# Cross attention's context, projection weights, statistics and first tile of X prepared in the tail of self-attention

## The chip, the cores and the metric

The kernel runs on one core of a Trainium2 chip. Its time is the device time of one launch in microseconds (us). The engines are TensorE (PE; its weight loads are PEld), VectorE (DVE), ScalarE (ACT), GpSimd (POOL) and SyncE (SP, which here only issues transfers). Each engine runs its own list of instructions in the order in which it was written and waits on semaphores for the others.

## The reference

One decoder layer on x (16 batches of 64 tokens, 512 wide), in three steps, each added to x:

```python
x = x + self_attention(layernorm(x))        # 32 heads, latent keys and values too, w_o and w_lo
x = x + cross_attention(layernorm(x), ctx)  # below
x = x + ffn(layernorm(x))                   # fp8 and int4 rounding

def cross_attention(q, k, ...):             # per batch: 64 channels, 512 columns; k = v = ctx
    qh = softmax(einsum('bcn,oc->bon', q, Wq), axis=-2) * SCALE   # 8 heads of 64
    kh = softmax(einsum('bcn,oc->bon', k, Wk), axis=-1)
    vh = einsum('bcn,oc->bon', v, Wv)
    out = einsum('bhde,bhdn->bhen', einsum('bhdn,bhen->bhde', kh, vh), qh)
    out = einsum('bcn,oc->bon', out, Wo) + bo
    return out / norm(out, axis=1) * g * 8
```

## The kernel before

The program is a row of phases, each a block of five instruction lists: `attention_phase`, `cross_phase`, `weight_phase` (statistics and quantisation for the feed-forward step) and `feed_forward_phase`. A block ends when every engine has finished its list; then all go on to the next block. X stays on the chip in eight tiles of 128 tokens; a tile holds two batches of 64.

**The tail of self-attention.** After the last head, PE makes eight output tiles (`out_tile(1, t)`, 24 matmuls of 512 columns each) into two banks in turn, and DVE adds each to X (`x_add`, L577). PE waits before tile t for the addition of tile t-2. Between them lie one last unit of the feed-forward weights (`unit_scales`, `unit_round`, `unit_product`, `unit_high`, `unit_low`) and its store by POOL. The order of the tiles (`token_tile`) is 0, 2, 4, 6, 1, 3, 5, 7.

**Cross attention.** 32-bit numbers are fed to PE as an fp16 high part (made by ACT) and an fp16 low part (what is left, made by POOL or DVE). Of a batch, the high part lies on one half of the 128 partitions and the low part on the other. The buffers are `x_w` for the split weights Wq and Wk, `x_CS` for the split context (16 batches; ACT's `context_high(n)`, then POOL's `context_low(n)`), `x_XS` for the split normalised X (`normed` on DVE, `x_high` on ACT, `x_low` on DVE). In the block's prologue SP issues the loads of the weights, of the eight tiles of context, of Wv and Wo, of the bias and the gain, of a constant and of `ct`, the transposed context. DVE takes the statistics of the eight tiles of X (L88, L95, L97), ACT the square root, and batch 0 goes through: `k_proj(0, j)` and `q_proj(0, i)` on PE, `k_max` (L1177, L1178) and `q_shift` (L1184, L1185) on DVE, `k_exp` and `q_exp` on ACT. Between the last `k_max` and the first `q_shift` DVE turns the gain into `x_g` (L1214), for which it waits until four small loads have landed (`small_loaded`). Then a loop runs over pairs of batches; its first and last passes are written out, the six between are a loop of the hardware. A pass computes batches n and n+1 while it projects the next one. In the first pass ACT and POOL make the remaining context parts between their other work.

Each row of DVE's list in the loop is one of a fixed order, so what delays one delays all behind it. POOL also divides by the sums of the softmax (`norm`, L1120), and from batch 3 on issues gathers.

## Time and profile before

| | us |
|---|---|
| median of 3 runs (lowest, highest) | 1631.99 (1627.57, 1633.78) |
| the profiled execution's own time | 1632.21 |
| its span in the trace | 1630.3 |
| busy over the span: PE, DVE, ACT, POOL | 1441.0, 1318.9, 808.5, 317.3 |
| last addition of self-attention begins | 1052.68 |
| cross attention's first transfer is issued | 1053.66 |
| the next block's first transfer is issued | 1337.47 |

The span is that of the instructions; the time of the execution has 1.91 us more around it. A time in the text is counted from the start of the span.

### The profile page before, as it was taken

How to read it: one execution, taken by the hardware profiler on the slowest of the kernel's cores; microseconds unless marked ns; L12 is line 12 of the kernel's file. 1: busy time of each engine (PE TensorE's matmuls, PEld its weight loads, DVE VectorE, ACT ScalarE, POOL GpSimd, SP SyncE). 2: the span in 40 equal slices, each digit the busy share in tenths (PEclk: the TensorE clock that was granted, in tenths of full speed). 3: DMA queues.
4: the chain of work that ended last, by engine and by line, in shares of the span. 5: the costliest groups of instructions: out<-in, count | busy, mean ns of one | idle time of the engine just before them, and what ended most of it. 6: DMA issues, size and time to landing. Idle time of an engine off the chain costs nothing. (4 is left out here: it accounts for less than half of the span.)

```text
span 1630.3 us, 33623 instructions
## 1 busy us (share of the span) xinstructions
PE 1441.0 (88%) x13927; PEld 902.8 (55%) x13927; DVE 1318.9 (81%) x1893; ACT 808.5 (50%) x1322; POOL 317.3 (19%) x281
## 2 busy tenths in 40 slices
PE   5787899999999999999999996868888887997577
PEld 3555556656666666666566563334544566664233
DVE  5697987987987987987987886288889876776995
ACT  3565564554555555655655642067766745221221
POOL 2011220220220220220230221035334332121000
PEclk9999999999999999999999998979999999999798
DMA  5111311311211210220210200120111113000000
GB/s 179 46 33 39 108 38 37 104 40 45 94 50 35 93 58 27 90 65 17 93 56 17 79 23 19 33 60 20 48 34 45 34 55 120 0 0 0 6 20 26
DMA packets 82350, 80.96 MB, mean 50 GB/s; under 512 B 15728, under 2 KB 63600, under 8 KB 82224
## 3 DMA queue, kind: packets, MB, share of 16 engines
q1 hardware_dynamic: 72768, 54.29, 11.0%
q0 software_dynamic: 9312, 24.66, 4.9%
q8 instruction: 99, 1.62, 0.4%
q14 instruction: 27, 0.22, 0.0%
q10 hardware_dynamic: 144, 0.16, 0.0%
HBM read 66.45 MB, written 12.65 MB: 49 GB/s over the span
## 5 line engine op out<-in xcount | busy, mean ns | idle before, releaser
L724 PE MATMUL OB<-o,aT 128*128 128x512 f16 x1536 | 339.9, 382 | 11.7 <-DVE o L507 11.7
L724 PEld LDWEIGHTS OB<-o,aT 128*128 128x128 f16 x1536 | 150.3, 98 | 197.1 <-issue 12.8
L724 PE MATMUL PJ<-w,XT 128*128 128x128 f16 x3072 | 185.9, 221 | 6.2 <-ACT lk_swap L378 6.2
L724 PEld LDWEIGHTS PJ<-w,XT 128*128 128x128 f16 x3072 | 180.6, 99 | 15.5 <-ACT lk_swap L378 8.7
L724 PE MATMUL PJ<-XT,w 128*128 128x512 f16 x768 | 172.9, 382 | 1.3 <-ACT lv L378 0.7
L378 ACT ACTIVATE lv<-PJ 128x512 f16<-128x512 f32 x64 | 38.2, 597 | 198.4 <-PE PJ L724 198.4
L367 POOL DMA_DIRECT2D scratch<-unit x22 | 12.7, 583 | 572.1 <-DVE unit L617 572.1
L724 PEld LDWEIGHTS PJ<-XT,w 128*128 128x128 f16 x768 | 73.7, 98 | 86.9 <-issue 4.0
L2035 PE MATMUL f_YB<-wd_ffn,f_hT 128*128 128x512 f16 (+1 forms) x264 | 69.2, 428 | 23.3 <-DVE f_hT L1948 23.3
L1120 POOL TENSOR_TENSOR x_qs<-x_qs,x_qsum 128x1024 f32<-128x1024 f32 x32 | 60.9, 1902 | 146.6 <-DVE x_qsum L1195 146.6
L659 DVE TENSOR_REDUCE k_raw<-s_sb 128x16 f32<-128x1024 f32 x32 | 39.0, 1220 | 51.4 <-ACT s_sb L469 51.4
L378 ACT ACTIVATE q_swap<-PJ 64x512 f32<-64x512 f32 x128 | 75.8, 592 | 1.5
L378 ACT ACTIVATE lk_swap<-PJ 64x512 f32<-64x512 f32 x128 | 75.8, 592 | 1.5
L577 DVE SCALAR_TENSOR_TENSOR X<-OB,X 128x512 f32<-128x512 f32 x64 | 43.8, 684 | 38.1 <-PE OB L724 38.1
L378 ACT ACTIVATE q_raw<-PJ 128x512 f32<-128x512 f32 x64 | 38.4, 599 | 68.3 <-PE PJ L724 68.1
L650 DVE TENSOR_TENSOR s_sb<-S,const 128x512 f32<-128x512 f32 x64 | 41.1, 684 | 36.2 <-PE S L848 36.2
L1322 PE MATMUL x_KB<-x_CS,x_w 128*128 (+1 forms) x128 | 38.2, 415 | 33.2 <-ACT x_ek L1030 23.3
L848 PE MATMUL S<-keys,qT 128*64 128x128 f32 x1024 | 64.1, 279 | 3.4 <-DVE aT L507 3.4
L2008 PE MATMUL f_GA<-w_ffn,f_A 128*128 128x344 f16 x384 | 62.8, 314 | 3.9 <-DVEq L1841 2.5
L848 PEld LDWEIGHTS S<-keys,qT 128*64 128x64 f32 x1024 | 56.3, 138 | 16.7 <-issue 13.7
L2035 PEld LDWEIGHTS f_YB<-wd_ffn,f_hT 128*128 128x128 f16 (+1 forms) x264 | 27.8, 108 | 62.9 <-DVE f_hT L1948 25.5
L2008 PE MATMUL f_UA<-w_ffn,f_A 128*128 128x344 f16 x384 | 61.2, 309 | 0.0
(263 smaller groups left out, 3049.1 us busy)
## 6 DMA issues: line engine op xcount, KB each, us to landing
w_raw<-w_q SPq DMA_DIRECT2D x32, 256.0 KB, 2.7
w_raw<-w_lv SPq DMA_DIRECT2D x32, 256.0 KB, 3.7
o_raw<-w_o SPq DMA_DIRECT2D x8, 1024.0 KB, 5.8
o_raw<-w_lo SPq DMA_DIRECT2D x8, 1024.0 KB, 9.0
scratch<-unit POOLq DMA_DIRECT2D x20, 256.0 KB, 2.7
p_down<-scratch_d SPq DMA_DIRECT2D x4, 688.0 KB, 7.1
X<-x SPq DMA_DIRECT2D x8, 256.0 KB, 4.9
kv_raw<-w_k SPq DMA_DIRECT2D x8, 256.0 KB, 4.3
```

The source lines that it names most:

```text
L367: pool.dma_start(scratch[u][r, :], unit16[0:d.n, u].rearrange("p a k -> p (a k)")).then_inc(u_stored, 16)
L378: return nc.scalar.activation(dst, src, ACT.Copy, scale=scale)
L577: nc.vector.scalar_tensor_tensor(X[:, t, :], OB[tile % 2][:, :], 1 / WS, X[:, t, :], ALU.mult, ALU.add).then_inc(x_added, 1)
L650: own.mark(nc.vector.tensor_tensor(s_sb[:, NT * kind:NT * kind + NT, :], S[:, kind::2, :], mask[:, 0:NT, :], ALU.add))
L659: own.link(nc.vector.tensor_reduce(rsum[:, :], s_sb[:, :, :], AX.X, ALU.add))
L724: last = nc.tensor.matmul(out, lhs(a), rhs(b), start=(n == 0), stop=(n == 3 * len(pairs) - 1))
L848: ins = nc.tensor.matmul(S[64 * s:64 * s + 64, 2 * t:2 * t + 2, :], qT[:, par, c], both[:, :, c], start=True, stop=True)
L1120: nc.gpsimd.tensor_tensor(v3, v3, r3, ALU.mult).then_inc(s["q_normed"], 1)
L1322: ins = nc.tensor.matmul(KB[j % 2][:, :], w16[:, 1, a, j * P:(j + 1) * P], mov, start=(a == 0), stop=(a == 1))
L2008: ins = nc.tensor.matmul(bank[:, 0:CW], A16[:, a, k, bass.ts(t, P)], w16[:, m, b, k, c * CW:(c + 1) * CW], start=(k == 0 and q == 0), stop ...
L2035: ins = nc.tensor.matmul(YB[:, :], hT[0:n, a, i, :], wd16[0:n, b, i, :], start=(i == 0 and q == 0), stop=(i == FT - 1 and q == 2))
```

## The change

Cross attention's buffers are no longer its own. Three rooms are made for the whole program: `room_whole` holds self-attention's XT, then the context, then a buffer of the feed-forward step; `room_four` holds four of self-attention's head buffers, then `x_CS`, then A16; `room_down` holds self-attention's output weights, the key and value weights and one half of LQ, then `x_XS`, `x_w` and `x_xn`, then the down weights. The raw projection weights lie in `kv_raw`, the statistics where the cosine and sine tables were.

What moves into the tail of self-attention: SP's loads of Wq and Wk (after the last use of `kv_raw`) and of the context (after the last projection); on ACT the high parts of the weights and of all 16 batches of context, a square root for the even tiles and the high part of batches 0 and 1 of X; on POOL the 16 low parts of the context, before the last store; on DVE the low part of the weights, the statistics of seven tiles (one behind each addition but the last), the aggregation of the even tiles, the reciprocal, tile 0 of the normalised X and its low part. In cross attention there stay the statistics of tile 7 and the aggregation, square root and reciprocal of the odd tiles. SP's order there changes too.

```diff
+def half_statistics(chain, nc, st, mv, rs, odd):
+    chain.wait()
+    for t in range(odd, NT, 2):
+        chain.mark(nc.vector.bn_aggr(mv[:, t, :], st[:, t, :]))
+    chain.wait()
+    return nc.vector.tensor_scalar(rs[:, odd::2], mv[:, odd::2, 1], EPS, None, ALU.add)
...
@@ attention_phase, sync @@
+            sp.wait_ge(kv_hi, 2 * ITERS)
+            sp.wait_ge(kv_lo, 2 * ITERS)
+            for q, src in enumerate((x_WqT, x_WkT)):
+                for r in range(2):
+                    sp.dma_start(xa.w_raw[64 * r:64 * r + 64, q, :], src).then_inc(xs["wqk_loaded"], 16)
+            sp.wait_ge(pj_full, ITERS * PJ_BODY + PJ_PRO - 10)
+            for t in range(NT):
+                sp.dma_start(xa.ctx_raw[:, t, :], ctx_in[t * P:(t + 1) * P, :]).then_inc(x_loaded[t], 16)
...
@@ gpsimd @@
+            def context_low(n):
+                t, r = divmod(n, 2)
+                a, b = slice(64 * r, 64 * r + 64), slice(64 - 64 * r, 128 - 64 * r)
+                pool.wait_ge(xs["cs_hi"], n + 1)
+                nc.gpsimd.tensor_tensor(xa.CS[b, n, :], xa.ctx_raw[a, t, :], xa.CS[a, n, :], ALU.subtract)\
+                    .then_inc(xs["cs_lo"], 1)
+                pool.wait_ge(xs["cs_lo"], n + 1)
...
             for p in range(len(PAIRS)):
+                if p == len(PAIRS) - 1:
+                    pool.wait_ge(u_in, 16 * sum(q.loads for q in PAIRS))
+                    for n in range(BATCH):
+                        context_low(n)
                 store(p)
...
@@ scalar @@
+            act.wait_ge(xs["wqk_loaded"], 64)
+            hi_of(xa.w16[:, :, 0, :], xa.w_raw[:, :, :]).then_inc(xs["wqk_hi"], 1)
+            act.wait_ge(q_roped, HEADS)
+            act.wait_ge(lk_roped, HEADS)
+            for n in range(BATCH):
+                t, r = divmod(n, 2)
+                c = slice(64 * r, 64 * r + 64)
+                act.wait_ge(x_loaded[t], 32)
+                hi_of(xa.CS[c, n, :], xa.ctx_raw[c, t, :], 1.0).then_inc(xs["cs_hi"], 1)
             unit_round(HEADS // 2)
             unit_high(HEADS // 2)
+            act.wait_ge(xs["var_ready"], 1)
+            nc.scalar.activation(xa.rs[:, 0::2], xa.rs[:, 0::2], ACT.Sqrt).then_inc(xs["root_ready"], 1)
+            act.wait_ge(xs["xn_ready"], 1)
+            for r in range(2):
+                c = slice(64 * r, 64 * r + 64)
+                hi_of(xa.XS[c, r, :], xa.xn[c, :], 1.0).then_inc(xs["xs_hi"], 1)
...
@@ vector @@
             o_low(2 * ITERS - 1)
+            dve.wait_ge(xs["wqk_hi"], 1)
+            lo_of(xa.w16[:, :, 1, :], xa.w_raw[:, :, :], xa.w16[:, :, 0, :], WS).then_inc(xs["wqk_lo"], 1)
             for t in range(NT):
...
                 x_add(t, out_before(ITERS, 0) + t)
+                if t == NT - 1:
+                    break
+                dve.wait_ge(x_added, out_before(ITERS, 0) + t + 1)
+                own.mark(layernorm_tile(nc, X, xa.st, token_tile(t)))
+                if t == 4:
+                    half_statistics(own, nc, xa.st, xa.mv, xa.rs, 0).then_inc(xs["var_ready"], 1)
+                if t == 5:
+                    dve.wait_ge(xs["root_ready"], 1)
+                    own.link(nc.vector.reciprocal(xa.rs[:, 0::2], xa.rs[:, 0::2]))
+                    nc.vector.tensor_scalar(xa.xn, X[:, 0, :], xa.mv[:, 0, 0:1], xa.rs[:, 0:1],
+                                            ALU.subtract, ALU.mult).then_inc(xs["xn_ready"], 1)
+                if t == 6:
+                    dve.wait_ge(xs["xn_ready"], 1)
+                    for r in range(2):
+                        a, b = slice(64 * r, 64 * r + 64), slice(64 - 64 * r, 128 - 64 * r)
+                        dve.wait_ge(xs["xs_hi"], r + 1)
+                        nc.vector.tensor_tensor(xa.XS[b, r, :], xa.xn[a, :], xa.XS[a, r, :], ALU.subtract)\
+                            .then_inc(xs["xs_lo"], 1)
...
@@ cross_phase, scalar @@
             for j in range(JT):
-                if j == 2:
-                    x_high(0)
                 k_exp(0, 0, j)
...
             copy(U[:, :], GB[:, :]).then_inc(s["u_ready"], 1)
-            context_high(2)
-            context_high(3)
...
-                    if first:
-                        for m in range(6 * par + 4, 6 * par + 7):
-                            context_high(m)
                     if par and not first and not last:
                         square(it - 1)
...
-                    if first:
-                        for m in range(6 * par + 7, 6 * par + 10):
-                            context_high(m)
...
@@ gpsimd @@
             for i in range(4):
                 norm(1 + i // 2, 1 - i // 2, i % 2)
-                pool.wait_ge(s["q_normed"], 3 + i)
-                for n in range(3 * i + 4, 3 * i + 7):
-                    context_low(n)
```

Line numbers of the changed kernel differ from those of the profile; the engines' lists name a tensor by the room that it lies in.

**DVE at the head of cross attention.** Before:

```order
L88 BN_STATS x_st<-X 128x6 x3
L1200 SCALAR_TENSOR_TENSOR x_w<-x_wraw,x_w 128x2x512 [waits x_wqk_hi]
L88 BN_STATS x_st<-X 128x6 x5
L95 BN_AGGR x_mv<-x_st 128x2 [waits x_own]
L95 BN_AGGR x_mv<-x_st 128x2 x7
L97 TENSOR_SCALAR x_rs<-x_mv 128x8 [waits x_own]
L1177 TENSOR_REDUCE x_kmax<-x_KB 128x1 [waits x_k_full]
```

After, where `const` is the place of the statistics:

```order
L88 BN_STATS const<-X 128x6
L104 BN_AGGR const<-const 128x2 [waits x_own]
L104 BN_AGGR const<-const 128x2 x3
L106 TENSOR_SCALAR const<-const 128x4 [waits x_own]
L1209 TENSOR_REDUCE x_kmax<-x_KB 128x1 [waits x_k_full]
```

The statistics of seven tiles, four aggregations and the low part of the weights are gone from ahead of the first `x_kmax`.

**DVE from the reciprocal to the gain**, some rows further on in the same list. Before:

```order
L1207 RECIPROCAL x_rs<-x_rs 128x8 [waits x_root_ready]
L1162 TENSOR_SCALAR x_xn<-X,x_mv,x_rs 128x512 [waits x_own]
L1177 TENSOR_REDUCE x_kmax<-x_KB 128x1 [waits x_k_full]
L1178 TENSOR_SCALAR x_knmax<-x_kmax 128x1 [waits x_own]
L1177 TENSOR_REDUCE x_kmax<-x_KB 128x1 [waits x_k_full]
L1178 TENSOR_SCALAR x_knmax<-x_kmax 128x1 [waits x_own]
L1170 TENSOR_TENSOR x_XS<-x_xn,x_XS 64x512 [waits x_xs_hi,x_xn_ready]
L1170 TENSOR_TENSOR x_XS<-x_xn,x_XS 64x512 [waits x_xs_hi]
L1214 TENSOR_SCALAR x_g<-x_graw 128x1 [waits x_small_loaded]
```

After, with the first row of `q_shift` behind it:

```order
L1234 RECIPROCAL const<-const 128x4 [waits x_root_ready]
L1209 TENSOR_REDUCE x_kmax<-x_KB 128x1 [waits x_k_full,x_own]
L1210 TENSOR_SCALAR x_knmax<-x_kmax 128x1 [waits x_own]
L1209 TENSOR_REDUCE x_kmax<-x_KB 128x1 [waits x_k_full]
L1210 TENSOR_SCALAR x_knmax<-x_kmax 128x1 [waits x_own]
L1239 TENSOR_SCALAR x_g<-x_graw 128x1 [waits x_small_loaded]
L1216 TENSOR_REDUCE x_qmax<-x_QB 128x8 [waits x_q_full,x_own]
```

Tile 0 of the normalised X and its two low parts are gone, so that the row that waits for `x_small_loaded` comes right behind the last `x_knmax`.

**SP's queue at the head of cross attention.** Before, from the loads of Wk on:

```order
L976 DMA x_wraw<-x_Wk 64x512
L977 DMA x_wraw<-x_Wk 64x512
L979 DMA x_ctx<-ctx 128x512
L981 DMA x_wv<-x_Wv 64x8x64
L982 DMA x_wo<-x_Wo 64x8x64
L979 DMA x_ctx<-ctx 128x512 x7
L984 DMA x_bias<-x_bo 64x1
L985 DMA x_graw<-x_g 64x1
L984 DMA x_bias<-x_bo 64x1
L985 DMA x_graw<-x_g 64x1
L987 DMA x_const<-shape_constants 128x160
L991 DMA x_ct<-ctxT 128x4x64 x2
```

After:

```order
L1051 DMA x_wv<-x_Wv 64x8x64
L1052 DMA x_wo<-x_Wo 64x8x64
L1056 DMA x_ct<-ctxT 128x4x64
L1060 DMA x_bias<-x_bo 64x1
L1061 DMA x_graw<-x_g 64x1
L1060 DMA x_bias<-x_bo 64x1
L1061 DMA x_graw<-x_g 64x1
L1063 DMA x_const<-shape_constants 128x160
L1056 DMA x_ct<-ctxT 128x4x64
```

Four loads of weights and eight of context are gone, and one of `ct` stands ahead of the four small loads of bias and gain.

## Rows read from the trace of the kernel before

**Rows 1.** Windows; length, busy by engine, PEclk, DMA share, GB/s

```profile
1050.00:1100.00 50.00, 28.84 (x149) 13.85 (x146) 38.05 (x74) 28.41 (x51) 15.30 (x11) 0.76 0.23 68
1150.00:1200.00 50.00, 42.31 (x236) 22.23 (x234) 46.30 (x88) 34.60 (x69) 17.99 (x14) 0.94 0.18 50
1196.00:1200.00 4.00, 4.00 (x12) 1.11 (x11) 3.90 (x8) 2.91 (x6) 0.82 (x2) 0.50 0.40 121
```

**Rows 2.** Timeline, self-attention's end; start, us, engine, line, tile, [idle before, releaser]

```profile
1012.25 0.91 POOL L355 DMA_INDIRECT unit_in<-w_down,p_idx_mid  x1 [0.30 <-issue]
...
1034.62 0.79 ACT L384 ACTIVATE unit_in<-unit_in 128x704 f32<-128x704 f32 x1 [29.98 <-DVE unit_in L603]
...
1052.68 0.69 DVE L577 SCALAR_TENSOR_TENSOR X<-OB,X 128x512 f32<-128x512 f32 x1 [4.49 <-PE OB L724]
```

**Rows 3.** Timeline of the start of cross attention, the same columns

```profile
1053.99 1.88 DVE L88 BATCH_NORM_STATS2 x_st<-X 128x6 f32<-128x512 f32 x3 [0.61 <-PEq L157]
...
1058.53 1.06 ACT L1003 ACTIVATE x_w<-x_wraw 128x1024 f16<-128x1024 f32 x1 [19.00 <-DMA x_wraw<-x_Wk]
...
1061.19 2.38 POOL L1126 TENSOR_TENSOR x_CS<-x_ctx,x_CS 64x512 f16<-64x512 f32 x2 [15.58 <-ACT x_CS L1003]
...
1062.44 1.86 PE L1322 MATMUL x_KB<-x_CS,x_w 128*128 128x512 f16 x4 [9.79 <-POOL x_CS L1126]
...
1063.85 0.64 DVE L95 BATCH_NORM_AGGREGATE x_mv<-x_st 128x2 f32<-128x6 f32 x8
...
1064.61 0.68 DVE L1177 TENSOR_REDUCE x_kmax<-x_KB 128x1 f32<-128x512 f32 x1
...
1069.74 0.15 DVE L1178 TENSOR_SCALAR x_knmax<-x_kmax 128x1 f32<-128x1 f32 x1
1069.92 1.40 DVE L1170 TENSOR_TENSOR x_XS<-x_xn,x_XS 64x512 f16<-64x512 f32 x2
...
1071.36 0.15 DVE L1214 TENSOR_SCALAR x_g<-x_graw 128x1 f32<-128x1 f32 x1
...
1071.82 0.69 DVE L1184 TENSOR_REDUCE x_qmax<-x_QB 128x8 f32<-128x512 f32 x1 [0.30 <-PE x_QB L1332]
```

**Rows 4.** Timeline of SP's queue, cross attention's start

```profile
1053.66 0.59 SPq L974 DMA_DIRECT2D x_wraw<-x_Wq  x1
...
1062.30 0.50 SPq L984 DMA_DIRECT2D x_bias<-x_bo  x1
...
1064.37 0.60 SPq L985 DMA_DIRECT2D x_graw<-x_g  x1
```

**Rows 5.** DMA issues from 1050 to 1100: KB each, median us to landing

```profile
x_bias<-x_bo SPq DMA_DIRECT2D x2, 0.2 KB, 3.7
x_graw<-x_g SPq DMA_DIRECT2D x2, 0.2 KB, 3.9
```

**Rows 6.** Timeline of the loop's first pass, batches 0 and 1

```profile
1092.24 4.29 POOL L1126 TENSOR_TENSOR x_CS<-x_ctx,x_CS 64x512 f16<-64x512 f32 x3
...
1092.74 2.77 DVE L1170 TENSOR_TENSOR x_XS<-x_xn,x_XS 64x512 f16<-64x512 f32 x2
...
1095.75 0.81 DVE L1274 TENSOR_SCALAR x_krec<-x_krec 128x4 f32<-128x4 f32 x1
...
1109.03 0.60 DVE L1274 TENSOR_SCALAR x_krec<-x_krec 128x4 f32<-128x4 f32 x1
...
1111.81 1.22 DVE L1194 TENSOR_REDUCE x_qsum<-x_qs 128x16 f32<-128x1024 f32 x1 [1.29 <-ACT x_qs L1037]
```

**Rows 7.** Timeline of DVE in later passes of the same loop

```profile
1158.23 1.40 DVE L1170 TENSOR_TENSOR x_XS<-x_xn,x_XS 64x512 f32 x2
...
1159.88 0.17 DVE L1274 TENSOR_SCALAR x_krec<-x_krec 128x4 f32<-128x4 f32 x1
```

**Rows 8.** Timeline of DVE, the same row in the next two passes

```profile
1187.78 1.40 DVE L1170 TENSOR_TENSOR x_XS<-x_xn,x_XS 64x512 f32 x2
...
1219.75 1.40 DVE L1170 TENSOR_TENSOR x_XS<-x_xn,x_XS 64x512 f32 x2
```

More of the change, by code:

```diff
@@ L151, with __init__ @@
 PAIRS = [Pair(p) for p in range(Pair.COUNT)]
+class Rooms:
+    def __init__(self, whole, four, down):
+        self.whole, self.four, self.down = whole[:, :], four[:, :], down[:, :]
+        self.sides = self.down[:, 0:8 * DM]
+        self.quarter = self.down[:, 8 * DM:10 * DM]
+        self.half = self.down[:, 10 * DM:11 * DM]
+class CrossBuffers:
+    def __init__(self, rooms, const):
+        self.ctx_raw = rooms.whole.rearrange("p (t n) -> p t n", n=DM)
+        self.CS = rooms.four.bitcast(F16).rearrange("p (b n) -> p b n", n=DM)
+        self.XS = rooms.sides.bitcast(F16).rearrange("p (b n) -> p b n", n=DM)
+        self.w16 = rooms.quarter.bitcast(F16).rearrange("p (q a n) -> p q a n", q=2, a=2)
+        self.xn = rooms.half
+        self.st = const[:, C_COS:C_COS + 6 * NT].rearrange("p (t s) -> p t s", s=6)
+        self.mv = const[:, C_COS + 6 * NT:C_COS + 8 * NT].rearrange("p (t s) -> p t s", s=2)
+        self.rs = const[:, C_SIN:C_SIN + NT]
+        self.w_raw = None
+CROSS_SEMAPHORES = ("wqk_loaded wvo_loaded small_loaded own var_ready root_ready xn_ready xs_hi xs_lo cs_hi cs_lo "
+                 "wqk_hi wqk_lo u_full u_ready k_full k_free kneg_ready q_full q_free q_exp "
+                 "qrec_ready q_normed t_full t_free g_full gt_ready m_full mt_ready y_full y_free sq_ready "
+                 "ss_full rec_ready bc_full ssroot_ready const2 ss_read x_scaled x_summed").split()
 def attention_phase(nc, X, const, const_in, x_loaded, x_in, w_q, w_k, w_v, w_o, w_lq, w_lk, w_lv, w_lo,
                     idx_in, idx_mid, ri_in_cols, ri_mid_cols, ri_mid_last, wT_blocks, wdT_blocks, scratch, scratch_d,
-                    u_stored, sem):
+                    u_stored, rooms, xa, ctx_in, x_WqT, x_WkT, xs, sem):
     with ExitStack() as ctx:
@@ L168, in attention_phase @@
         sin8 = const[:, C_SIN:C_SIN + SEQ].unsqueeze(1).to_broadcast([P, BATCH, SEQ])
-        XT = sb("XT", [P, 2, KT, TOK], F16)
-        LQ = sb("LQ", [P, 2, TOK], F16)
+        XT = rooms.whole.bitcast(F16).rearrange("p (a k n) -> p a k n", a=2, k=KT)
+        LQ = [rooms.half.bitcast(F16), sb("LQ_low", [P, TOK], F16)[:, :]]
         u_scale = sb("u_scale", [P, 2, DM // QB16])
@@ L178, in attention_phase @@
         w_raw = sb("w_raw", [P, 2, NW, P])
+        kv_raw = sb("kv_raw", [P, 2 * KT, P])
+        xa.w_raw = kv_raw[:, :, :].rearrange("p (q k) n -> p q (k n)", q=2)
         w16 = sb("w16", [P, 2, 2, NW, P], F16)
-        kv_raw = sb("kv_raw", [P, 2 * KT, P])
-        kv16 = sb("kv16", [P, 2, 2 * KT, P], F16)
-        o_raw = sb("o_raw", [P, 2, GROUP, DM])
+        kv16 = rooms.quarter.bitcast(F16).rearrange("p (l k n) -> p l k n", l=2, k=2 * KT)
+        o_raw = rooms.sides.rearrange("p (u a n) -> p u a n", u=2, a=GROUP)
         o16 = sb("o16", [P, 2, 2 * GROUP, DM], F16)
-        q_raw = sb("q_raw", [P, TOK])
-        lk_raw = sb("lk_raw", [P, TOK])
+        q_raw, lk_raw, q_swap, lk_swap = (rooms.four[:, i * TOK:(i + 1) * TOK] for i in range(4))
         k_raw = sb("k_raw", [P, TOK])
-        q_swap = sb("q_swap", [P, TOK])
-        lk_swap = sb("lk_swap", [P, TOK])
         k_swap = sb("k_swap", [P, TOK])
@@ L784, in lk_steps @@
                     step(base, k + 2 + c, lambda out, c=c: project(
-                        out[:, :], [(head_w(par, KT), lambda b: LQ[:, b, c * HALF:(c + 1) * HALF])]))
+                        out[:, :], [(head_w(par, KT), lambda b: LQ[b][:, c * HALF:(c + 1) * HALF])]))
             def lv_step(base, k, par, c):
@@ L900, in _, with cross_phase @@
                 out_tile(1, t)
-def cross_phase(nc, X, stats, const, const_in, gather_rows, ctx_loaded, ctx_in, ctxT_in, WqT, WkT, Wv, WoT, bo, gain, sem):
+def cross_phase(nc, X, stats, const, const_in, gather_rows, xa, ctxT_in, Wv, WoT, bo, gain, s, sem):
     with ExitStack() as stack:
@@ L963, in cross_phase @@
         BC = (KB[1], QB[1], KB[0], QB[0])
-        names = ("wqk_loaded wvo_loaded small_loaded own var_ready root_ready xn_ready xs_hi xs_lo cs_hi cs_lo "
-                 "wqk_hi wqk_lo u_full u_ready k_full k_free kneg_ready q_full q_free q_exp "
-                 "qrec_ready q_normed t_full t_free g_full gt_ready m_full mt_ready y_full y_free sq_ready "
-                 "ss_full rec_ready bc_full ssroot_ready const2 ss_read x_scaled x_summed").split()
-        s = {n: sem("x_" + n) for n in names}
         ct_loaded = [sem("x_ct_loaded0"), sem("x_ct_loaded1")]
@@ L1157, in normed @@
             def normed(t):
-                if not (type(t) is int and t == 0):
-                    dve.wait_ge(s["xs_lo"], 2 * t)
-                    dve.wait_ge(s["xs_hi"], 2 * t)
+                dve.wait_ge(s["xs_lo"], 2 * t)
+                dve.wait_ge(s["xs_hi"], 2 * t)
                 mean = mv[:, bass.ds(t, 1), 0:1].rearrange("p o n -> p (o n)")
```

91 lines of the change are left out of this document (26 added, 65 removed).

## The prediction

> **What bounds the kernel now.** I read the profile from coarse to fine. The windows show where the change lies: in 1050 to 1100, the end of self-attention and the start of cross attention, no engine is busy for more than 38.05 of 50 us, and TensorE's granted clock is 0.76 on average; in 1150 to 1200, well inside the loop over batches, DVE is busy for 46.30 of 50 us [rows 1]. So there is a hole at the border, and behind it a loop that DVE bounds. The timeline of the border shows what the hole is. The last addition of self-attention ends at 1052.68 + 0.69 = 1053.37 [rows 2]. SP issues its first load at 1053.66 [rows 4], ACT can split the weights only at 1058.53, after a wait for the load of Wk, POOL makes the first low part of the context at 1061.19, and PE starts the first projection at 1062.44 after 9.79 us without work [rows 3]. Beside this DVE goes through eight tiles of statistics, and aggregates them from 1063.85 on, and its first `x_kmax` is at 1064.61. From there a chain of short steps runs to the first row of `q_shift` (`x_qmax`) at 1071.82. Loads, splits and statistics are thus on the path for some 11 us, while in the tail of self-attention DVE idles 4.49 us ahead of an addition, and ACT stood idle for 29.98 us up to 1034.62, so from 1004.64 on [rows 2].
>
> **The head of cross attention.** The work that goes away there is the wait for loads, the two splits, seven statistics and four aggregations. What is left ahead of the first `x_kmax` on DVE: one row of statistics, 1.88 / 3 = 0.63 us, from 1053.99 to 1054.62; four aggregations at 0.64 / 8 each, 0.32 us, and 0.03 us ahead of them as before (1063.85 against the end of the eighth row), to 1054.97; then 0.12 us to `x_kmax`, as now from 1064.49 to 1064.61 [rows 3]: 1055.09. PE's two projections for it need no more data. They are free to start with the block; four matmuls at half clock took 1.86 us, so the first two take 0.93 and are done by 1055. The whole chain of `k_max` and `k_exp` then runs as before, with its load of ACT's table for Exp (the one for Sqrt goes into the tail). It is 1064.61 - 1055.09 = 9.5 us earlier, and the fourth `x_knmax`, which ended at 1069.74 + 0.15 = 1069.89, ends at 1060.4.
>
> Behind it DVE made the low part of tile 0 (1.40 us, to 1071.32), then the gain at 1071.36, then `x_qmax`, 0.46 us after it, of which 0.30 was a wait for PE [rows 3]. The low part is gone, and PE's `q_proj` no longer waits for it. So DVE would reach the gain 11.0 us earlier than 1071.36. But here a wait that was covered comes out: the gain waits for four small loads. Before, they were issued from 1062.30 to 1064.37, and had long landed. Now SP issues Wv, Wo and one `ct` first, at the pace of these rows, (1064.37 - 1062.30) / 3 = 0.69 us each: the first small load goes out at 1053.66 + 2.07 = 1055.73, the last at 1057.80 [rows 4]. Such a load took 3.7 to 3.9 us to land [rows 5], so the gain starts at 1061.7 and not at 1060.4, and `x_qmax` 0.16 us later at 1061.9. **The first term is 1071.82 - 1061.9 = 9.9 us.** Those landings were measured while 2 MB of context were on their way; if in the emptier queue they took under 2.6 us, nothing would wait, and the term would be 1071.82 - 1060.6 = 11.2. I take the measured row, and keep 9.9 to 11.2.
>
> A page of the Trainium skill, "DMA: Bandwidth & Descriptors" (its part on where the fixed cost goes), gives about 2.0 us as the fixed cost of a transfer, with next to nothing for these few bytes. By that the last small load would be there at 1059.8, DVE would not wait, and the total below would be 14.6. The rows say 3.7 to 3.9, and I go by them.
>
> **The first pass of the loop.** From `x_qmax` on DVE is the bound: it works through, with two waits of some 1 us for ACT's exponentials, which stay. In the first pass it is slower than later in the same rows, where POOL subtracts context beside it: two rows of `x_XS` take 2.77 us under a POOL row of 4.29 us [rows 6] and 1.40 us later [rows 7]; `x_krec` takes 0.81 and 0.60 [rows 6] against 0.17 [rows 7]. That is 1.37 + 0.64 + 0.43 = 2.44 us. At 1111.81 it waits 1.29 us for ACT, which has three high parts of context in its list ahead of that batch's copies [rows 6]; I take 1.0 of that. **The second term is 3.4 us.** Its lower bound is 0.5, if DVE, being faster, meets waits for PE and ACT instead; the upper is 4.2, with smaller rows beside POOL too. Apart from that ACT and POOL lose 16 short rows each there, which cost nothing, since DVE sets the pace.
>
> **The tail.** Its work must fit. DVE: a row of statistics behind each addition, 0.63 us, and at two tiles another 1 to 1.5 us, against 4.49 us of idle time at each [rows 2]. ACT: one split of 1.06 us and sixteen high parts. With the context issued after the last projection, some 50 us before the border, they can start at 1004.64 and take no longer than the low parts do on POOL, and the last unit's rounding was not due until 1034.62 [rows 2]. POOL: sixteen low parts after its last gather, issued at 1012.25 [rows 2]. Say that it lands by 1016. One low part takes 2.38 / 2 = 1.19 us [rows 3] to 4.29 / 3 = 1.43 us [rows 6], so all take 19 to 23 us, to 1039 at the latest; the store behind them was to wait for DVE's last low part in any case. The border at 1053.37 stays, and these edits cost nothing. If the cover were gone, POOL would be late first: its store, and with it the end of the block.
>
> The rooms add no wait of their own within self-attention: the same semaphores guard the same data. The sum is 9.9 + 3.4 = 13.3 us, off the profiled execution's 1632.2 us: **1618.9 us**. The median of the runs shown, 1631.99, is within 0.3 us of that execution, so I leave it.
>
> **Rivals.** *Head only.* The loop's first pass keeps its length, because PE and ACT are then the next bound: 1632.2 - 9.9 - 0.5 = 1621.8 us. For it: later passes also wait; the rows of `x_XS` at 1158.23, 1187.78 and 1219.75 lie 29.55 and 31.97 us apart [rows 7, 8]. Against it: those passes carry work that the first does not.
>
> *The start costs more.* Before, PE and ACT had nothing to do in the block's first microseconds, so what they need to get going was hidden. DVE began 0.62 us after its last addition [rows 2, 3]; for PE and ACT no row tells. If they started late by the landing time of a transfer, 3.9 us, the chain would be 3.9 us later, DVE would reach the gain at 1064.3, past the small loads, and the first term would be 7.3: 1621.5 us. The Trainium skill speaks for this rival ("Runtime: NRT & Kernel Launch", on instruction fetch): a branch to code outside the fetched pages makes the engine fetch them before it goes on, and each block begins with a branch. No row here shows such a fetch, and DVE's row is against one.
>
> *Given back by the clock.* At 1196 to 1200 PE is granted half clock, 1.2 GHz [rows 1], and the pass around it is the 2.4 us longer one of the pair above [rows 7, 8]. Batches now meet such stretches at other places. One more or one less is 2.4 us; four more would leave 1632.2 - 13.3 + 9.6 = 1628.5, within half a per cent of before. For it: in the head PE stays lightly loaded. Against it: only every second pass shows one now.
>
> *Slower: POOL ends the block.* If each of the sixteen low parts took over (1053.4 - 1016) / 16 = 2.3 us in the tail, the block would end late, and from 3.2 us each all of the gain is lost. At 4 us, POOL would end at 1080 and its store 1.5 later: 28 us late, 1632.2 + 28 - 13.3 = 1647 us. DVE works beside it there, and rows beside DVE were the slow ones; but the slowest of them took 1.43.
>
> **Numbers.** A measurement of this kernel tells about 0.5% from no change, 8.2 us; that is 1623.8 us. Chances: the forecast with its bounds (14.6 + 0.8 of gain at most, 10.4 at least) 0.58; head only 0.13; a later start 0.12; the clock, with three or more stretches more, 0.12; POOL, or another loss in the tail, 0.05. The likeliest case alone spans 1632.2 - 15.4 = 1616.8 to 1621.8, and a stretch of half clock less or more widens it to 1614.4 to 1624.2. That holds about 8 in 10 over all cases: head only and the later start lie in it. Faster by over 0.5%: the first three cases with a little off for one more stretch, 0.83 + 0.02 from the clock's better half: 0.85. Within 0.5%: 0.11. Slower: 0.04.
>
> **What would show it.** Right: the first `k_proj` within 1.5 us of the first row of cross attention, `x_qmax` near 1062, DVE waiting some 1.3 us for the small loads ahead of the gain, `x_XS` of batch 2 at 1.40 us, the last addition of self-attention still near 1052.7, and the next block some 13 us earlier than 1337.5. Wrong: an idle ACT or PE at the border, a POOL row of context that ends near 1050, an addition in the tail that no longer waits for PE, or more stretches of half clock in the loop.

## The result, and the profile after

The changed kernel takes **1616.47 us** (median of 4 runs, 1615.46 to 1618.30) against 1631.88 us (4 runs, 1627.57 to 1633.78): a ratio of 0.9899, with a 95% interval of 0.9880 to 0.9918. Two later series of the same kernel gave 0.9895 (0.9878 to 0.9912) and 0.9914 (0.9896 to 0.9931). The profiled execution took 1616.28 us with a span of 1614.3, so 16.0 us of the span are gone. That is 2.7 us more than the 13.3 of the prediction, and inside its range.

The windows, with the columns of [rows 1] and two stretches more:

```profile
1050.00:1100.00 50.00, 39.02 (x216) 20.01 (x216) 41.35 (x85) 29.54 (x58) 11.41 (x6) 0.86 0.08 18
1150.00:1200.00 50.00, 45.80 (x264) 25.04 (x263) 43.33 (x84) 35.17 (x72) 18.57 (x13) 0.95 0.17 43
1056.00:1068.00 12.00, 9.79 (x50) 3.78 (x50) 8.69 (x18) 4.35 (x10) 1.90 (x1) 0.50 0.15 30
1072.00:1112.00 40.00, 34.19 (x200) 18.85 (x200) 38.19 (x74) 29.73 (x60) 10.13 (x6) 1.00 0.05 10
```

From 1050 to 1100 DVE now works for 41.35 us instead of 38.05, and PE for 39.02 instead of 28.84 [rows 1]. From 1056 to 1068 PE is granted half clock (0.50, 1.2 GHz), behind four microseconds in which it was busy for 1.12. From 1072 on the clock is full for 40 us, and DVE is busy for 38.19 of them.

The tail of self-attention in the timeline (start, us, engine, line, tile, idle before it and its releaser):

```profile
1006.39 10.41 ACT L434 ACTIVATE room_four<-room_whole 64x512 f16<-64x512 f32 x16
...
1013.19 0.92 POOL L399 DMA_INDIRECT unit_in<-w_down,p_idx_mid  x1 [0.30 <-issue]
1021.24 19.80 POOL L417 TENSOR_TENSOR room_four<-room_whole,room_four 64x512 f16<-64x512 f32 x16 [7.13 <-issue]
...
1038.54 2.89 DVE L681 SCALAR_TENSOR_TENSOR unit_in<-unit_in,u_scale 128x352 f32<-128x352 f32 x2
1041.77 0.69 DVE L648 SCALAR_TENSOR_TENSOR X<-OB,X 128x512 f32<-128x512 f32 x1 [0.35 <-PE OB L815]
...
1044.48 0.89 DVE L688 TENSOR_TENSOR unit<-unit_in,unit 128x704 f16<-128x704 f32 x1
...
1045.93 1.57 POOL L408 DMA_DIRECT2D scratch_d<-unit  x2 [4.89 <-DVE unit L688]
...
1052.13 0.69 DVE L648 SCALAR_TENSOR_TENSOR X<-OB,X 128x512 f32<-128x512 f32 x1 [2.33 <-PE OB L815]
```

All 16 parts of the context fit: ACT makes the high parts in 10.41 us, POOL the low parts in 19.80 us, and POOL then still waits 4.89 us until DVE's low part of the unit lets it store. The last addition still waits for PE (2.33 us; before 4.49 [rows 2]) and ends at 1052.82, against 1053.37. That 0.55 us is not a gain: in the other two profiles of this kernel the same row ended at 1055.06 and 1053.31.

The head of cross attention, the same columns:

```profile
1053.12 0.66 SPq L1051 DMA_DIRECT2D x_wv<-x_Wv  x1
...
1053.30 1.02 PE L1347 MATMUL x_KB<-room_four,room_down 128*128 128x512 f16 x4 [1.21 <-ACTq L1075]
1053.44 0.69 DVE L88 BATCH_NORM_STATS2 const<-X 128x6 f32<-128x512 f32 x1 [0.61 <-PEq L195]
1054.17 0.38 DVE L104 BATCH_NORM_AGGREGATE const<-const 128x2 f32<-128x6 f32 x4
...
1054.66 0.68 DVE L1209 TENSOR_REDUCE x_kmax<-x_KB 128x1 f32<-128x512 f32 x1
...
1057.29 0.60 SPq L1061 DMA_DIRECT2D x_graw<-x_g  x1
...
1058.28 0.69 DVE L1209 TENSOR_REDUCE x_kmax<-x_KB 128x1 f32<-128x512 f32 x1 [1.88 <-PE x_KB L1347]
...
1059.80 0.15 DVE L1210 TENSOR_SCALAR x_knmax<-x_kmax 128x1 f32<-128x1 f32 x1
1059.87 0.14 DVE L1239 TENSOR_SCALAR x_g<-x_graw 128x1 f32<-128x1 f32 x1
1060.05 0.69 DVE L1216 TENSOR_REDUCE x_qmax<-x_QB 128x8 f32<-128x512 f32 x1
...
1063.91 1.22 DVE L1226 TENSOR_REDUCE x_qsum<-x_qs 128x16 f32<-128x1024 f32 x1 [1.12 <-ACT x_qs L1096]
```

From the last addition to the first `x_qmax` it was 1071.82 - 1053.37 = 18.45 us [rows 2, 3]; now it is 1060.05 - 1052.82 = 7.23. So 11.22 us of the 16.0 come from here. The gain's row follows the last `x_knmax` at once: there is no wait for the small loads. The issues of transfers from 1050 to 1062 (KB each, median us to landing) say why:

```profile
x_bias<-x_bo SPq DMA_DIRECT2D x2, 0.2 KB, 2.4
x_graw<-x_g SPq DMA_DIRECT2D x2, 0.2 KB, 2.4
```

They land in 2.4 us, not in the 3.7 to 3.9 of [rows 5]: the last one, issued at 1057.29, is there at 1059.7, 0.2 us before the row needs it.

The first pass runs from the first `x_qmax` to DVE's `normed` of tile 2, which before is the row

```profile
1117.63 0.54 DVE L1162 TENSOR_SCALAR x_xn<-X,x_mv,x_rs 128x512 f32 x1
```

and after

```profile
1102.26 0.54 DVE L1194 TENSOR_SCALAR room_down<-X,const 128x512 f32 x1
```

The pass is now 1102.26 - 1060.05 = 42.21 us long; before it was 1117.63 - 1071.82 = 45.81, so 3.60 us come from here. DVE's groups in that stretch (line, operation, tile, count, busy us, mean ns, idle before and its releaser):

```profile
L1226 DVE TENSOR_REDUCE x_qsum<-x_qs 128x16 f32<-128x1024 f32 x6 | 7.3, 1216 | 2.5 <-ACT x_qs L1096 2.5
...
L1202 DVE TENSOR_TENSOR room_down<-room_down 64x512 f16<-64x512 f32 x2 | 1.4, 685 | 0.1
...
L1299 DVE TENSOR_SCALAR x_krec<-x_krec 128x4 f32<-128x4 f32 x2 | 0.3, 170 | 0.1
```

Two low parts of X take 1.4 us instead of 2.77, two rows of `x_krec` 0.3 instead of 0.81 + 0.60 [rows 6]. Of the waits for ACT 2.5 us are left: two of 1.12 at the start of the pass, as before, and a third of 0.22, which was 1.29 [rows 6].

The later passes changed their pattern and not their length. The row of [rows 7, 8] now stands at

```profile
1140.23 1.40 DVE L1202 TENSOR_TENSOR room_down<-room_down 64x512 f32 x2
...
1171.07 1.40 DVE L1202 TENSOR_TENSOR room_down<-room_down 64x512 f32 x2
...
1201.85 1.40 DVE L1202 TENSOR_TENSOR room_down<-room_down 64x512 f32 x2
```

and so 30.84 and 30.78 us apart; before, 29.55 and 31.97 took turns, 30.76 on average.

| stretch of the profiled execution, us | before | after | gone |
|---|---|---|---|
| span up to the end of the last addition | 1053.37 | 1052.82 | 0.55 |
| from there to the first `x_qmax` | 18.45 | 7.23 | 11.22 |
| from there to `normed` of tile 2 | 45.81 | 42.21 | 3.60 |
| from there to the last `x_y` row | 208.81 | 209.13 | -0.32 |
| from there to the end of the span | 303.86 | 302.91 | 0.95 |

### The profile page after: what moved, and what is told of

It is laid out like the page before. It is cut to its first block and busy times, and to the rows that moved or that the text cites. A ratio compares the mean times of both kernels' runs of the same rounds, so it can differ in the third digit from the quotient of the medians.

```text
span 1614.3 us, 33625 instructions
## 1 busy us (share of the span) xinstructions
PE 1441.7 (89%) x13927; PEld 903.4 (56%) x13927; DVE 1320.3 (82%) x1895; ACT 809.6 (50%) x1323; POOL 315.2 (20%) x281
## 5 line engine op out<-in xcount | busy, mean ns | idle before, releaser
L434 ACT ACTIVATE room_four<-PJ 64x512 f32<-64x512 f32 (+1 forms) x384 | 228.1, 594 | 95.9 <-PE PJ L815 91.7
L815 PE MATMUL PJ<-w,room_whole 128*128 128x128 f16 x3072 | 184.3, 220 | 6.2 <-ACT room_four L434 6.2
L815 PEld LDWEIGHTS PJ<-w,room_whole 128*128 128x128 f16 x3072 | 178.9, 99 | 15.5 <-ACT room_four L434 8.7
L815 PE MATMUL PJ<-room_whole,w 128*128 128x512 f16 x768 | 174.0, 384 | 0.7 <-ACT lv L434 0.7
L815 PEld LDWEIGHTS PJ<-room_whole,w 128*128 128x128 f16 x768 | 74.3, 99 | 87.0 <-issue 4.7
L2060 PE MATMUL f_YB<-room_down,f_hT 128*128 128x512 f16 (+1 forms) x264 | 69.3, 429 | 23.2 <-DVE f_hT L1973 23.2
L583 DVE TENSOR_TENSOR room_four<-room_four,const 128x1024 f32<-128x1024 f32 x64 | 77.9, 1218 | 0.0
L2033 PE MATMUL f_GA<-w_ffn,room_four 128*128 128x344 f16 x384 | 62.9, 315 | 4.9 <-DVEq L1866 2.5
L1347 PE MATMUL x_KB<-room_four,room_down 128*128 (+1 forms) x128 | 38.6, 417 | 26.2 <-ACT x_ek L1089 24.9
L2033 PE MATMUL f_UA<-w_ffn,room_four 128*128 128x344 f16 x384 | 61.3, 309 | 0.0
```

The costliest lines, as they stand in the source:

```text
L434: return nc.scalar.activation(dst, src, ACT.Copy, scale=scale)
L583: own.mark(nc.vector.tensor_tensor(w3, w3, sin8, ALU.mult))
L815: last = nc.tensor.matmul(out, lhs(a), rhs(b), start=(n == 0), stop=(n == 3 * len(pairs) - 1))
L1347: ins = nc.tensor.matmul(KB[j % 2][:, :], w16[:, 1, a, j * P:(j + 1) * P], mov, start=(a == 0), stop=(a == 1))
L2033: ins = nc.tensor.matmul(bank[:, 0:CW], A16[:, a, k, bass.ts(t, P)], w16[:, m, b, k, c * CW:(c + 1) * CW], start=(k == 0 and q == 0), stop ...
L2060: ins = nc.tensor.matmul(YB[:, :], hT[0:n, a, i, :], wd16[0:n, b, i, :], start=(i == 0 and q == 0), stop=(i == FT - 1 and q == 2))
```

## The experiments

Each kernel is the changed one with the edit shown. Ratios are to the kernel before, in runs beside it. By "pass" I mean the stretch of the third row of the table, by "head" that of the second.

**The first pass: who pays for the context parts?** One series took the changed kernel itself and three others. First the changed kernel, and all context parts but those of batch 0 and 1 back in the first pass:

> The changed kernel itself, unaltered, as the measure for the three variants beside it. Both theories expect what was measured, 1616.5 us, ratio 0.990 to before; from the first x_qmax (batch 0) to the x_xn row of tile 2 it should take 42.2 us again, against 45.8 in the kernel before.

```diff
# e1: tail of self-attention, on ACT and on POOL
-            for n in range(BATCH):
+            for n in range(2):
# cross attention: the calls of the kernel before
+            context_high(2)
+            context_high(3)
...
+                        for m in range(6 * par + 4, 6 * par + 7):
+                            context_high(m)
...
+                for n in range(3 * i + 4, 3 * i + 7):
+                    context_low(n)
```

> Only batches 0 and 1 of the context are split in the tail; the other 14 high parts (ACT) and low parts (POOL) go back to their old places in the first pass of the loop. Theory (the head gave some 11 us, and the first pass some 3.6 because ACT and POOL lost this work): 1620.1 us, the stretch from the first x_qmax to the x_xn of tile 2 back at 45.8 us, x_XS of batches 2 and 3 at 2.8 us. Rival (all of the gain is from the head, or was luck of this one trace in the loop): 1616.5 us and 42.2 us.

Then the same for POOL alone (ACT's high parts stay in the tail), and for ACT alone: there ACT makes 14 high parts a second time in the first pass, into a buffer that is not yet in use.

> Only POOL's 14 low parts go back into the first pass; ACT's high parts stay in the tail. Theory (DVE's rows were slow because POOL subtracted beside them): x_XS back at 2.8 us and x_krec at 0.6 to 0.8, +2.4 us, 1618.9 us. Rival (the high parts in ACT's list were what held the first pass): x_XS as slow, but caught up in a wait, 1616.5 us.

> ACT makes the 14 high parts a second time, at their old places in the first pass, into a buffer that nobody reads; POOL stays free there. Theory: DVE waits about 1 us for ACT once in the pass, as it did before at 1111.81, 1617.5 us. Rival (ACT's list set the first pass): about +3.6 us, 1620.1 us. If neither, +0: ACT's rows are hidden behind DVE.

Measured: 0.9895 (0.9878 to 0.9912) for the changed kernel, 0.9926 (0.9910 to 0.9942) with both back, 0.9917 (0.9903 to 0.9931) with POOL's, 0.9918 (0.9903 to 0.9933) with ACT's. These intervals overlap, so the traces have to tell. The passes are 43.49, 46.21, 46.02 and 44.62 us. The first of them met a stretch of half clock that the changed kernel's first profile did not (0.78 and 0.80 from 1088 to 1096, and a wait of 1.49 us for ACT behind it); the third met one too (0.50 and 0.65) and has the same wait. Without such a stretch in its second half the pass of the changed kernel is 42.21, and 42.20 in another profile of it. Against it, both back cost 4.0 us. Between the two that met the stretch, POOL's parts cost 46.02 - 43.49 = 2.5. The third wait for ACT in the changed kernel of this series:

```profile
1099.86 1.22 DVE L1226 TENSOR_REDUCE x_qsum<-x_qs 128x16 f32<-128x1024 f32 x1 [1.49 <-ACT x_qs L1096]
```

and two waits with both back:

```profile
1086.94 1.22 DVE L1253 TENSOR_REDUCE x_qsum<-x_qs 128x16 f32<-128x1024 f32 x1 [0.43 <-ACT x_qs L1101]
...
1101.27 1.22 DVE L1253 TENSOR_REDUCE x_qsum<-x_qs 128x16 f32<-128x1024 f32 x1 [1.29 <-ACT x_qs L1101]
```

DVE's rows with POOL's low parts back, in the timeline:

```profile
1081.35 2.77 DVE L1216 TENSOR_TENSOR room_down<-room_down 64x512 f16<-64x512 f32 x2
...
1084.37 0.80 DVE L1313 TENSOR_SCALAR x_krec<-x_krec 128x4 f32<-128x4 f32 x1
```

With ACT's high parts made again these rows are 1.40 and 0.17 us long, and there are two waits, at full clock (1.00 from 1072 to 1112):

```profile
1080.58 1.40 DVE L1215 TENSOR_TENSOR room_down<-room_down 64x512 f16<-64x512 f32 x2
...
1084.26 1.22 DVE L1239 TENSOR_REDUCE x_qsum<-x_qs 128x16 f32<-128x1024 f32 x1 [0.97 <-ACT x_qs L1101]
...
1098.55 1.22 DVE L1239 TENSOR_REDUCE x_qsum<-x_qs 128x16 f32<-128x1024 f32 x1 [1.57 <-ACT x_qs L1101]
```

So the two costs are told apart, and are what the prediction named: beside POOL, DVE's rows stretch by 2.4 us; with ACT's parts, DVE waits. But they don't add. ACT's parts alone cost 44.62 - 42.21 = 2.4 us. With POOL's there too they cost 1.1 to 1.5 (waits of 0.43 and 1.29 us instead of 0.22; the 0.43 stands behind a stretch with a clock of 0.70, so it may be the clock's). A DVE that POOL has slowed reaches ACT's results later and would wait less, which fits these waits; no run tests that reason by itself. The Trainium skill, "SBUF — State Buffer" (the section on SBUF's two separate sides), says that a DVE row with two inputs in SBUF and a POOL row that reads SBUF exclude each other for the whole instruction. The row of two low parts fits: 1.37 us longer, which is about one of POOL's low parts (1.24 us each in the tail).

**The head: do the small loads wait for what lies ahead of them?** A transfer of 2 MB (the context, seen as one tensor) into a buffer not yet in use is put ahead of the four small loads (DVE also waits for its end ahead of the loop, where it has long landed):

```diff
+            sp.dma_start(y[:, :, :], const_big).then_inc(extra, 16)
             for r in range(2):
```

> The changed kernel with one load of 2 MB more (the context once again, into the buffer y, which is written over later) issued just ahead of the four small loads of bias and gain. Theory (the small loads landed in 2.4 us because the queue was empty; in 3.7 to 3.9 before, because 2 MB of context were under way): they land in 3.7 us or more again, the gain row waits about 2 us, 1618.5 us. Rival (2.4 us is what a load of 0.2 KB takes, whatever else is under way): the last lands 0.6 us later by its later issue, the gain waits some 0.4 us, 1616.9 us.

The ratio is 0.9946 (0.9929 to 0.9964), a median of 1625.29 us where 1618.5 was expected. The gain's row of the timeline:

```profile
1066.22 0.15 DVE L1242 TENSOR_SCALAR x_g<-x_graw 128x1 f32<-128x1 f32 x1 [6.22 <-DMA x_graw<-x_g]
```

and the issues:

```profile
x_y<-ctx SPq DMA_DIRECT2D x1, 2048.0 KB, 10.0
...
x_graw<-x_g SPq DMA_DIRECT2D x2, 0.2 KB, 7.8
```

The wait exists, as the prediction had it; its size was far off what I expected of this run (6.22 us, not 2). A load of 0.2 KB lands in 2.4 us when little is on its way, in 3.7 to 3.9 when 2 MB were issued over the 9 us before it [rows 5], and in 7.8 when 2 MB were issued just ahead of it. Whether the small load waits for its turn in SyncE's queue or shares the engines that carry both loads, no run here separates. The head grew by 6.3 us to 13.54. The pass behind it, with the same rows as in the changed kernel, took 44.72 us, 2.5 more, with half clock in it (0.50 from 1094 to 1098).

**The statistics and tile 0 back in cross attention**, with the weights and the context left in the tail:

```diff
# self-attention, DVE and ACT: statistics, square root, tile 0 of X leave the tail
-                own.mark(layernorm_tile(nc, X, xa.st, token_tile(t)))
...
# cross attention, DVE
-            own.mark(layernorm_tile(nc, X, stats, NT - 1))
-            half_statistics(own, nc, stats, mv, rs, 1).then_inc(s["var_ready"], 1)
+            for t in range(NT):
+                own.mark(layernorm_tile(nc, X, stats, t))
+            layernorm_finish(own, nc, stats, mv, rs).then_inc(s["var_ready"], 1)
...
+            normed(0)
```

> Loads and splits of weights and context stay in the tail, the statistics of all eight tiles and tile 0 of the normalised X go back to the head of cross attention. Theory (once the data are there, DVE's list is the path in the head): seven rows of statistics at 0.63 and four aggregations at 0.08, 4.7 us, put the first x_kmax at about 59.4 - 54.7 = 4.7 us later, the split of tile 0 adds 1.5 to 2.6, so 1616.5 + 6.8 = 1623.3 us. Rival (the loads and splits alone were the path; statistics are hidden behind the projections): 1617 us.

The ratio is 0.9956 (0.9940 to 0.9973), with a head of 13.45 us, 6.2 more. In the timeline:

```profile
1053.13 4.84 DVE L88 BATCH_NORM_STATS2 const<-X 128x6 f32<-128x512 f32 x8 [0.61 <-PEq L195]
...
1058.77 0.68 DVE L1188 TENSOR_REDUCE x_kmax<-x_KB 128x1 f32<-128x512 f32 x1
```

The first `x_kmax` is 4.4 us later against the border, and the rest of the 6.2 is tile 0 of X. The small loads landed in 2.3 to 2.4 us here too, so it was the loads ahead of them, and not DVE's order, that made this 3.7 to 3.9 before. So with loads and splits gone, DVE's own rows are worth 6.2 of the 11.2 us at the head, and the other 5.0 are what loads and splits cost beside them. This split holds in this order only: before, PE began its first projection 9.07 us behind the border [rows 2, 3], so loads and splits alone would hold the first `x_kmax` back almost as long, and the two delays hide each other. No run put them back alone. The pass of this run was 2.5 us longer, with half clock (0.62 and 0.52) from 1092 to 1100.

**The tail: how much room has POOL?** Two kernels make low parts a second time, with the same values; first all sixteen, then eight.

```diff
-                    for n in range(BATCH):
+                    for n in list(range(BATCH)) * 2:                      # e6
+                    for n in list(range(BATCH)) + list(range(8)):         # e8
                         context_low(n)
                 store(p)
```

> POOL makes the 16 low parts twice over in the tail. In the changed kernel they ran from 1021.24 to 1041.04. Theory (the tail has some 11 us of room on POOL and then POOL ends the block): 16 more at 1.24 us end at 1060.8, the store comes after them, so the border moves from 1052.8 to about 1062.5, +9.7 us, 1626.2 us. Rival (POOL's work in the tail already slows the additions through DVE): the additions move too, and it costs more than 9.7; or, if POOL's end is not waited for, 1616.5 us.

With all sixteen twice the ratio is 0.9998 (0.9983 to 1.0013): the whole gain is gone, some 7 us more than was expected. The timeline shows where most of that is (the pass, 44.71 us with half clock in it, adds 2.5):

```profile
1062.00 1.57 POOL L408 DMA_DIRECT2D scratch_d<-unit  x2
...
1068.47 0.66 SPq L1051 DMA_DIRECT2D x_wv<-x_Wv  x1
...
1068.79 0.69 DVE L88 BATCH_NORM_STATS2 const<-X 128x6 f32<-128x512 f32 x1 [15.10 <-PEq L195]
```

POOL has issued its store by 1063.57, but the next block begins at 1068.47, 4.9 us later; behind DVE's last addition it begins after 0.3. To see whether POOL ends late only when it is very late:

> Eight of the sixteen low parts of the context are made a second time on POOL in the tail, with the same values. Theory: POOL leaves the block some 4.6 us after the issue of its store, as in the run that made all sixteen twice (store issued by 1063.57, next block at 1068.47). In the changed kernel that is 1047.50 + 4.6 = 1052.1, only 0.7 us ahead of the border at 1052.82. With 24 low parts of 1.24 us from 1021.2 POOL is done at about 1051.0, the store's issue at 1052.6, and the next block's first transfer comes at about 1057.2 to 1057.5, 4.3 us later than the 1053.1 of the changed kernel; the first row of q_shift is some 4 to 4.5 us later behind it, and the time is about 4.2 us more than that of the changed kernel beside it. Rival: the block may end as soon as POOL has issued its store, with 5 us to spare in the changed kernel; then 1052.6 is still ahead of DVE's last addition, the border stays at 1052.8, and the time is that of the changed kernel within 1 us.

The ratio is 0.9942 (0.9927 to 0.9956), beside 0.9914 of the changed kernel in the same series: 5.8 us by the medians, where 4.2 was expected. The timeline:

```profile
1049.88 1.57 POOL L408 DMA_DIRECT2D scratch_d<-unit  x2
...
1051.34 0.69 DVE L648 SCALAR_TENSOR_TENSOR X<-OB,X 128x512 f32<-128x512 f32 x1 [0.85 <-PE OB L815]
...
1056.35 0.66 SPq L1051 DMA_DIRECT2D x_wv<-x_Wv  x1
```

The store is issued by 1051.45, ahead of the end of the addition (1052.03), and yet the block begins at 1056.35, again 4.9 us behind POOL. So in the changed kernel POOL, done at 1047.50, lets the next block begin at 1047.50 + 4.9 = 1052.4, and DVE, done at 1052.82, at 1052.82 + 0.3 = 1053.1: only 0.7 us were left (1.4 and 1.3 in the other two profiles of this kernel). Is it the store that takes so long to finish, or POOL? The eight rows are put behind the store:

```diff
                 if p + 1 < len(PAIRS):
                     gather(p + 1)
+            for n in range(8):
+                context_low(n)
```

> As in the run with 24 low parts, but the eight repeated low parts of the context stand behind POOL's last store instead of ahead of it, so that POOL's last row is a subtraction and no transfer. The store is issued at about 1045.9 to 1047.5 as in the changed kernel, the eight rows follow and end at about 1047.5 + 8 x 1.24 = 1057.4. Theory: what holds the block is the store that POOL issued; its end comes 4.6 to 4.9 us behind the issue, here at 1052.1 to 1052.4, and is past by the time the rows end. Then the next block's first transfer comes 0.3 to 0.6 us behind the last row, as it did behind DVE's last addition: 1057.7 to 1058.0, the first row of q_shift 4.7 us later than in the changed kernel, 1621. Rival: POOL leaves the block some 4.8 us late whatever its last row is; then the next block's first transfer comes at 1062.2, the first row of q_shift 9.1 us later, 1625.6.

The ratio is 0.9957 (0.9944 to 0.9971). The timeline:

```profile
1047.96 1.57 POOL L408 DMA_DIRECT2D scratch_d<-unit  x2 [5.95 <-DVE unit L690]
1049.60 10.39 POOL L417 TENSOR_TENSOR room_four<-room_whole,room_four 64x512 f16<-64x512 f32 x8
...
1064.91 0.66 SPq L1053 DMA_DIRECT2D x_wv<-x_Wv  x1
```

POOL's last subtraction ends at 1059.99 and the next block begins at 1064.91: 4.9 us again, though the store's transfers had landed within 2.5 us of their issue. My theory, that the store holds the block, falls; the rival holds: POOL leaves this block some 4.9 us after its last row, whatever that is. It is not so at every block's end: at the end of cross attention in the changed kernel POOL's last row ends at 1319.10 and the next block begins at 1322.01, so that POOL takes 2.9 us at the most:

```profile
1316.58 2.52 POOL L1182 TENSOR_TENSOR X<-X,x_ek 128x512 f32<-128x512 f32 x2 [0.97 <-DVE x_ek L1263]
...
1322.01 2.55 SPq L1555 DMA_DIRECT2D p_down<-scratch_d  x4
```

What POOL does in those microseconds no row of the trace names. From 1060 to 1064.9 of the last run no DMA queue moves a packet, that of the instructions included, so it is no transfer that the profile shows; what it is stays open.

**Can the head be shorter?** DVE's statistics of the last tile, the second square root and its reciprocal are not needed until `normed` of an odd tile. The statistics go behind the first two `k_max`, the root behind the `k_exp` on ACT, both `q_sum` and then the reciprocal behind all of `q_shift`, and the small loads ahead of Wv, Wo and `ct`. DVE's part of it:

```diff
# DVE, the first rows of cross attention
-            own.mark(layernorm_tile(nc, X, stats, NT - 1))
-            half_statistics(own, nc, stats, mv, rs, 1).then_inc(s["var_ready"], 1)
...
# DVE, behind the first two k_max
-            dve.wait_ge(s["root_ready"], 2)
-            own.link(nc.vector.reciprocal(rs[:, 1::2], rs[:, 1::2]))
+            own.mark(layernorm_tile(nc, X, stats, NT - 1))
+            half_statistics(own, nc, stats, mv, rs, 1).then_inc(s["var_ready"], 1)
...
# DVE, behind all of q_shift
+            for half in range(2):
+                q_sum(0, 0, half)
+            dve.wait_ge(s["root_ready"], 2)
+            own.link(nc.vector.reciprocal(rs[:, 1::2], rs[:, 1::2]))
```

> An attempt at a faster version: in the head DVE takes the first two x_kmax before the statistics of tile 7, ACT's square root of the odd tiles comes after the four k_exp, so that the table for Exp is loaded while ACT is idle; all four q_shift come before the two sums q_sum; the small loads are issued first. Theory (in the head of the changed kernel the path is DVE's statistics, 1.2 us, ACT's table load, 1.28 us, and two waits of 1.12 us for ACT's exponentials): 1616.5 - 1.3 - 2.2 = 1613.0 us. Rival (ACT's two table loads in the middle, or PE at half clock, take it back): 1616.5 us.

> The changed kernel itself, beside the two others of this call. Both theories: 1616 to 1617.5 us, its ratio to the kernel before 0.989 to 0.990, first row of q_shift some 7.2 us behind the last addition of self-attention.

> The changed kernel with two orders changed at the head of cross attention: the statistics of the last tile, the second square root and its reciprocal go behind the first k_max, k_exp and gain, where the first row of q_shift doesn't need them, and SP issues the four small loads ahead of Wv, Wo and ct. Theory: at the head the first k_max waited for nothing but rows that stood ahead of it, so q_shift comes 5.7 us behind the border instead of 7.2, and the waits of 1.12 us for q_exp behind it go too; in all 3 us less than the changed kernel beside it, about 1613.5. Rival: the loop behind gives it back by its stretches of half clock, and the time is that of the changed kernel within 1 us.

The first series gave 0.9887 (0.9861 to 0.9912). The second gave 0.9878 (0.9862 to 0.9894), 1614.00 us, beside 0.9914 (0.9896 to 0.9931), 1618.33 us, for the changed kernel: the two intervals just part. The timeline of the first:

```profile
1053.28 0.69 DVE L1208 TENSOR_REDUCE x_kmax<-x_KB 128x1 f32<-128x512 f32 x1 [1.11 <-PE x_KB L1346]
...
1057.86 0.69 DVE L1215 TENSOR_REDUCE x_qmax<-x_QB 128x8 f32<-128x512 f32 x1
```

Its border is at 1052.16, so the head is 5.70 us long (5.66 in the second), against 7.23. The pass is 40.76 and 41.41 us, since the two waits of 1.12 us for ACT are gone: with both `q_sum` rows behind all of `q_shift`, ACT's exponentials are done when DVE comes to them. Not all of the 2.24 is gained, as the third wait for ACT is 0.97 and 1.57 us instead of 0.22. By these stretches it is 2.4 to 3.0 us better, by the medians of the second series 4.3. In the first series its interval overlaps that of the changed kernel, so the size is less sure than the stretches.

## Why the prediction was right, and where it was off

**What bounds the kernel.** Right. The hole at the border was made of loads, splits and statistics; putting the statistics and tile 0 back returned 6.2 us of it, and a new order at the head (of DVE, ACT and SP together) was worth another 1.5.

**The first term, 9.9 us, measured 11.2.** This is the term that was mis-sized, and only in one step: the landing of the four small loads. The chain up to the last `x_knmax` came as worked out: `x_kmax` was forecast 1.72 us behind the border and came 1.84 behind it, the end of the last `x_knmax` 7.0 and 7.13. Then I had DVE wait 1.3 us, with 3.7 to 3.9 us to landing; they took 2.4. That is the other bound that the text gives, under 2.6 us and a term of 11.2. I chose the row, although the text itself said that it was measured behind 2 MB, and in the changed kernel nothing of that size is there. The page of the Trainium skill that the prediction weighed, "DMA: Bandwidth & Descriptors" (its part on where the fixed cost goes), with about 2.0 us, was nearer, and its consequence, no wait, was what came. The long load put in front, and the 2.3 to 2.4 us with the statistics back, showed that the row was no error either: it is the price of what else is on its way.

**The second term, 3.4 us, measured 3.6.** Right in its parts, too: 1.37 us at `x_XS`, 1.07 at `x_krec` (0.34 for 1.41), and a wait for ACT that fell from 1.29 to 0.22, where I took 1.0. That the parts are no independent costs, as ACT's alone is worth 2.4 us, the prediction didn't see; it didn't need it, since both went at once. (ACT and POOL lose 14 short rows each in the pass, not 16; no term hangs on that.) In the profile with half clock in the pass, 1.3 us of the term were missing.

**The tail costs nothing.** Right in the sum, wrong in the margin. POOL began at 1021.24 and not at 1016, as its idle time behind the last gather was 7.13 us, and ended its parts at 1041.04, not by 1039; the 4.89 us ahead of the store took that up. DVE paid where it met POOL, which the prediction had not counted, out of its idle time: two rows of L681 took 2.89 us, where the kernel before has

```profile
1037.75 0.95 DVE L610 SCALAR_TENSOR_TENSOR unit_in<-unit_in,u_scale 128x352 f32<-128x352 f32 x2
```

That idle time was not 4.49 us at each tile, as the prediction took it: three additions of the kernel before waited for 2.56, 3.62 and 3.69 us. The addition behind L681 now waits for 0.35, so DVE's margin was thin there too.

The step that failed here is the *point of decision* of the slower rival: 2.3 us for each low part, POOL's end at 1053.4. POOL lets the next block begin only 4.9 us after its last row, so that any delay of the store by more than some 0.7 us moves the border. The sixteen parts had (1045.93 - 1021.24) / 16 = 1.54 us each until the store, against 1.24 needed; the point lies near 1.6 us. The longest row of POOL that I had, 1.43 us, is close to that. At 5 in 100 this rival was priced too low for a margin that I had not measured.

**The rivals.** *Head only* fell: the pass is 3.6 us shorter. *The start costs more* fell: PE's first projection began 0.48 us behind the border and DVE's first row 0.62. No run here shows the stall that the Trainium skill ("Runtime: NRT & Kernel Launch", on instruction fetch) describes; POOL's 4.9 us stand at the end of a block, and no row ties them to a fetch. *Given back by the clock* fell on the mean: from the first pass to the last `x_y` row the loop is 0.32 us longer. But the clock is what a single profile of this kernel scatters by: a pass of 42.2 or 43.5 us, according to whether the stretch of half clock falls into its second half, and of 44.7 us in three runs that left its rows as they are and made the head longer (the 2 MB load, the statistics back, sixteen parts twice).

**The rest of the 2.7 us.** 1.3 from the landing, 0.2 from the pass, 0.55 from a border that varies by over 2 us between profiles of the same kernel, and 0.95 - 0.32 from the stretches behind. These last two I don't count as effects of the change.
